# GpSimd's waiting product moved to the end of its tick, and a first set of loads sent ahead, in a Mamba pair with FFN

## The diff under test

In a tick whose dBu product is the first of four (the one that waits for a sum of y) GpSimd issues this product after all else of the tick; in the other ticks it stays first. At the start the loads are sent in another order, with a semaphore of its own for the five weight loads of the first front (`s_w_first`); its x is sent ahead of them. TensorE and VectorE wait for these only, and the exponential of A and the scaling wait moves to the tick of the projection to B and C. In the first front alone, odd channel blocks put their taps into `dd` and not `tmp4`.

```diff
+        def tap_place(c, b):
+            return dd[:, :, :, :].rearrange("p a w t -> p (a w) t") if early(c, 0) and b % 2 else tmp4
...
-            for q in (1, 0):
+            load_x(0)
+            load_small(0, *small[0], s_w_first)
             for q in range(NQ):
...
+                load_small(q, *small[3], s_w_first)
+                sp.dma_start(conv_bs[:, q, :], conv_b[q]).then_inc(s_w_first, 16)
...
+            load_small(1, *small[0], s_w_small)
+            load_x(1)
...
         def _(pe):
-            pe.wait_ge(s_prep, 1)
-            pe.wait_ge(s_w_small, 16 * (2 * 8 + 3))
+            pe.wait_ge(s_w_first, 16 * 5)
...
                 def xproj():
                     j = job("P")
+                    if early(c, 0):
+                        pe.wait_ge(s_prep, 1)
+                        pe.wait_ge(s_w_small, 16 * 14)
...
         def _(act):
-            act.wait_ge(s_w_small, 16 * (2 * 8 + 3))
-            nc.scalar.activation(a_neg[:, :, :, :], a_neg[:, :, :, :], ACT.Exp).then_inc(s_a, 1)
-            act.wait_ge(s_prep, 1)
+            act.wait_ge(s_conv_w, 1)
...
                     if ks[0] == 0:
                         act.wait_ge(s_halo, n + 1)
-                        if not (early(c, 0) and b == 0):
-                            act.wait_ge(s_conv, n)
+                        if not (early(c, 0) and b < 2):
+                            act.wait_ge(s_conv, n - 1 if early(c, 0) else n)
...
+                        if k == P_TICK and early(c, 0):
+                            weights_exp()
...
                 for k in range(UNITS):
-                    if "scan" in parts and k + LEAD < UNITS:
-                        dbu_of(u, k + LEAD, early(c, 1) and hh == 0)
-                    if "front" in parts and k + LEAD >= UNITS:
-                        dbu_of(un, k + LEAD - UNITS, early(c, 0))
+                    def next_dbu():
+                        if "scan" in parts and k + LEAD < UNITS:
+                            dbu_of(u, k + LEAD, early(c, 1) and hh == 0)
+                        if "front" in parts and k + LEAD >= UNITS:
+                            dbu_of(un, k + LEAD - UNITS, early(c, 0))
+                    waits_for_sum = (k + LEAD) % BLK == 0
+                    if not waits_for_sum:
+                        next_dbu()
...
+                    if waits_for_sum:
+                        next_dbu()
...
         def _(dve):
-            dve.wait_ge(s_w_small, 16 * (2 * 8 + 3))
+            dve.wait_ge(s_w_first, 16 * 5)
+            nc.vector.tensor_scalar(conv_ws[:, :, :, :], conv_ws[:, :, :, :], 0.5, None, ALU.mult)
+            nc.vector.tensor_scalar(conv_bs[:, :, :], conv_bs[:, :, :], 0.5, None, ALU.mult).then_inc(s_conv_w, 1)
+            dve.wait_ge(s_w_small, 16 * 14)
             nc.vector.tensor_scalar(in_w[:, :, :, DI:], in_w[:, :, :, DI:], 0.5, None, ALU.mult)
```

More of the change, by code:

```diff
@@ L246, in mamba_pair_ffn_kernel @@
         s_w_small = sem("small_weights_loaded")
+        s_w_first = sem("first_weights_loaded")
+        s_conv_w = sem("conv_weights_scaled")
         s_prep = sem("small_weights_scaled")
@@ L341, in _, with load_x, load_small @@
             ]
-            for q in (1, 0):
+            def load_x(q):
                 sp.dma_start(x_in[:, q, :, :], xT[q, :, 0:T].rearrange("(k p) t -> p k t", p=P)).then_inc(s_x[q], 16)
+            def load_small(q, dst, src, how, signal):
+                sp.dma_start(dst[:, q, :, :], src[q].rearrange(how, p=P)).then_inc(signal, 16)
+            load_x(0)
+            load_small(0, *small[0], s_w_first)
             for q in range(NQ):
-                for dst, src, how in small:
-                    sp.dma_start(dst[:, q, :, :], src[q].rearrange(how, p=P)).then_inc(s_w_small, 16)
+                load_small(q, *small[3], s_w_first)
+                sp.dma_start(conv_bs[:, q, :], conv_b[q]).then_inc(s_w_first, 16)
+            load_small(0, *small[1], s_w_small)
+            for q in range(NQ):
                 sp.dma_start(dt_w[HP * q:HP * q + R, :], dt_wT[q]).then_inc(s_w_small, 16)
-                for dst, src in ((conv_bs, conv_b), (dt_bs, dt_b), (d_skip, Dp)):
+                for dst, src in ((dt_bs, dt_b), (d_skip, Dp)):
                     sp.dma_start(dst[:, q, :], src[q]).then_inc(s_w_small, 16)
             sp.dma_start(a_neg[:, :, :, :], A_log).then_inc(s_w_small, 16)
+            load_small(1, *small[0], s_w_small)
+            load_x(1)
+            load_small(1, *small[1], s_w_small)
+            for q in range(NQ):
+                load_small(q, *small[2], s_w_small)
             sp.dma_start(ident[:, :], ident_in).then_inc(s_w_small, 16)
@@ L666, in taps @@
                     n = 4 * un + b
+                    place = tap_place(c, b)
                     if ks[0] == 0:
                         act.wait_ge(s_halo, n + 1)
-                        if not (early(c, 0) and b == 0):
-                            act.wait_ge(s_conv, n)
+                        if not (early(c, 0) and b < 2):
+                            act.wait_ge(s_conv, n - 1 if early(c, 0) else n)
                         if b == 0 and not early(c, 0):
@@ L673, in taps @@
                     for k in ks:
-                        nc.scalar.activation(tmp4[:, k, :], xh[:, b % 2, k:k + T], ACT.Identity,
+                        nc.scalar.activation(place[:, k, :], xh[:, b % 2, k:k + T], ACT.Identity,
                                              bias=conv_bs[:, qn, b:b + 1] if k == TAPS - 1 else 0.0,
@@ L685, in xc_tanh, with weights_exp @@
                     nc.scalar.activation(xc[:, qn, b, :], xc[:, qn, b, :], ACT.Identity, bias=1.0).then_inc(s_xth1, 1)
+                def weights_exp():
+                    act.wait_ge(s_w_small, 16 * 14)
+                    nc.scalar.activation(a_neg[:, :, :, :], a_neg[:, :, :, :], ACT.Exp).then_inc(s_a, 1)
+                    act.wait_ge(s_prep, 1)
                 def dt_b_c_out():
@@ L851, in conv_add @@
                     pool.wait_ge(s_taps, TAPS * (n + 1))
-                    nc.gpsimd.tensor_tensor(tmp4[:, 0:2, :], tmp4[:, 0:2, :], tmp4[:, 2:4, :], ALU.add).then_inc(s_pairs, 1)
+                    place = tap_place(c, b)
+                    nc.gpsimd.tensor_tensor(place[:, 0:2, :], place[:, 0:2, :], place[:, 2:4, :], ALU.add).then_inc(s_pairs, 1)
                     pool.wait_ge(s_pairs, n + 1)
-                    nc.gpsimd.tensor_tensor(xh[:, b % 2, 0:T], tmp4[:, 0, :], tmp4[:, 1, :], ALU.add).then_inc(s_conv, 1)
+                    nc.gpsimd.tensor_tensor(xh[:, b % 2, 0:T], place[:, 0, :], place[:, 1, :], ALU.add).then_inc(s_conv, 1)
                 def xc_silu(b):
@@ L920, in _ @@
         def _(dve):
-            dve.wait_ge(s_w_small, 16 * (2 * 8 + 3))
+            dve.wait_ge(s_w_first, 16 * 5)
+            nc.vector.tensor_scalar(conv_ws[:, :, :, :], conv_ws[:, :, :, :], 0.5, None, ALU.mult)
+            nc.vector.tensor_scalar(conv_bs[:, :, :], conv_bs[:, :, :], 0.5, None, ALU.mult).then_inc(s_conv_w, 1)
+            dve.wait_ge(s_w_small, 16 * 14)
             nc.vector.tensor_scalar(in_w[:, :, :, DI:], in_w[:, :, :, DI:], 0.5, None, ALU.mult)
-            nc.vector.tensor_scalar(conv_ws[:, :, :, :], conv_ws[:, :, :, :], 0.5, None, ALU.mult)
-            nc.vector.tensor_scalar(conv_bs[:, :, :], conv_bs[:, :, :], 0.5, None, ALU.mult)
             dve.wait_ge(s_a, 1)
```

## The computation

```python
xz = einsum('bld,ed->ble', x, in_w);  xh, z = split(xz, 2)
xc = silu(causal_conv4(xh, conv_w) + conv_b)
dt, B, C = split(einsum('bld,ed->ble', xc, xproj_w), [32, 48])
delta = softplus(dt @ dt_w.T + dt_b);  A = -exp(A_log)
dA = exp(delta[..., None] * A);  dBu = delta[..., None] * B[:, :, None, :] * xc[..., None]
h = h * dA_t + dBu_t;  y_t = einsum('bds,bs->bd', h, C_t)      # over 8192 steps
y = (y + xc * D) * silu(z);  out = y @ out_w.T
x = layernorm(x + concat(out1, out2))
x = layernorm(x + (silu(x @ w_gate.T) * (x @ w_up.T)) @ w_down.T)
```

## Baseline

| | |
|---|---|
| median of 3 runs | 4575.74 us (4570.12 to 4575.94) |
| profiled execution | 4564.77 us, span 4563.0 us |
| VectorE busy | 4212.9 us, 92% of the span |
| GpSimd busy | 4006.5 us, 88% |
| TensorE busy (matmul) | 3715.8 us, 81% |
| ScalarE busy | 2929.8 us, 64% |
| VectorE busy from 400 to 1400 us | 972.65 of 1000 us |
| GpSimd busy from 400 to 1400 us | 935.14 of 1000 us |
| GpSimd, dBu (line 840), 1024 times | 2365 ns each; idle ahead of them 228.8 us, of which 146.9 us ended by the sum of y |

### One profiled run, no edit

How to read it: one execution, slowest core, us unless ns; L and a number is a source line. 1 busy time by engine, 2 the same in 40 slices (tenths; PEclk the granted TensorE clock), 3 DMA queues, 4 the chain that set the end, 5 groups by cost and what they waited for, 6 DMA issues and landing times.

```text
span 4563.0 us, 61238 instructions
## 1 busy us (share of the span) xinstructions
PE 3715.8 (81%) x14592; PEld 2078.7 (46%) x14592; DVE 4212.9 (92%) x4445; ACT 2929.8 (64%) x6242; POOL 4006.5 (88%) x2284
## 2 busy tenths in 40 slices
PE   2445888888888888888889888888988888888888
PEld 0112544444445454544445454445545454444566
DVE  2999999999999999999999999999999999999951
ACT  4656666676676676667667666667666666766531
POOL 4889999999999999999999999999999999999841
PEclk7667999999999999999999999999989999999999
DMA  3544556445455544555554455554545565454532
GB/s 119 161 146 123 164 158 178 148 131 152 144 169 161 171 143 129 160 151 169 166 162 139 140 148 157 166 165 148 150 132 160 155 176 158 133 155 135 166 101 80
DMA packets 332575, 680.82 MB, mean 149 GB/s; under 512 B 87104, under 2 KB 88384, under 8 KB 332160
## 3 DMA queue, kind: packets, MB, share of 16 engines
q1 hardware_dynamic: 332160, 676.19, 50.8%
HBM read 583.58 MB, written 92.27 MB: 148 GB/s over the span
## 4 chain that ended last, share of the span: by engine, by line
DVE 33%; POOL 19%; PE 19%; issue 15%; ACT 7%; SPq 2%; DMA 2%; DVEq 1%; ACTq 0%; POOLq 0%
PE misc L488 16%; DVE dA L968 14%; DVE states L978 11%; POOL states L840 10%; POOL tmp L852 4%; PE y L488 4%; ACT dA L651 3%; DVE states L968 2%; DVE hid L1000 2%; POOL xc L859 1%; POOL xh L854 1%; DVE misc L1014 1%; SPq L421 1%; ACT tmp L674 1%; DMA dd_rep<-dd_scratch 1%
## 5 line engine op out<-in xcount | busy, mean ns | idle before, releaser
L840 POOL TENSOR_TENSOR states<-dd_rep,b_rep 128x1024 f32<-128x1024 f32 x1024 | 2407.2, 2365 | 228.8 <-PE y L488 146.9
L968 DVE TENSOR_TENSOR_SCAN dA<-dA,carry,states 128x512 f32<-128x512 f32 x1856 | 2344.5, 1277 | 76.3 <-ACT dA L651 73.0
L651 ACT ACTIVATE dA<-dd_rep,a_neg 128x512 f32<-128x512 f32 x2048 | 1329.4, 682 | 809.1 <-DVE states L978 737.1
L488 PE MATMUL misc<-xnT,gate_up_w 128*128 128x256 f32 x6144 | 1432.1, 391 | 69.5 <-ACT xnT L744 56.8
L488 PEld LDWEIGHTS misc<-xnT,gate_up_w 128*128 128x128 f32 x6144 | 1176.9, 195 | 437.6 <-issue 251.2
L978 DVE TENSOR_TENSOR states<-dA,c_rep 128x1024 f32<-128x1024 f32 x928 | 1117.7, 1204 | 0.2 <-ACT carry L631 0.2
L488 PE MATMUL y<-states,fold 128*32 128x512 f32 x4096 | 619.8, 732 | 524.7 <-DVE states L978 524.5
L488 PE MATMUL misc<-down_w,hid 128*128 128x512 f32 x1536 | 687.0, 594 | 0.8 <-DVE xn L945 0.8
L488 PE MATMUL misc<-x_in,in_w 128*128 128x512 f32 x1024 | 522.4, 635 | 80.7 <-DVE xn L945 52.7
L488 PEld LDWEIGHTS y<-states,fold 128*32 128x32 f32 x4096 | 123.1, 124 | 905.0 <-issue 620.2
L488 PEld LDWEIGHTS misc<-down_w,hid 128*128 128x128 f32 x1536 | 289.2, 190 | 367.2 <-issue 360.7
(11 more groups left out here) (65 smaller groups left out, 3326.9 us busy)
## 6 DMA issues: line engine op xcount, KB each, us to landing
dd_rep<-dd_scratch SPq DMA_DIRECT2D x4096, 64.0 KB, 2.0
gate_up_w<-gu_scratch SPq DMA_DIRECT2D x384, 512.0 KB, 4.5
dd_scratch<-dd SPq DMA_DIRECT2D x128, 512.0 KB, 5.5
b_rep<-bc_scratch SPq DMA_DIRECT2D x256, 128.0 KB, 2.9
c_rep<-bc_scratch SPq DMA_DIRECT2D x256, 128.0 KB, 3.1
x_in<-xT_dram SPq DMA_DIRECT2D x32, 512.0 KB, 4.4
res<-x_dram SPq DMA_DIRECT2D x16, 1024.0 KB, 6.3
out_dram<-xn SPq DMA_DIRECT2D x32, 512.0 KB, 3.6
```

Source lines behind the costliest of these rows:

```text
L488: return nc.tensor.matmul(out_, lhsT, rhs, start=(k == 0), stop=(k == n - 1), skip_group_check=True)
L651: nc.scalar.activation(dA[:, k % 2, j, :], dd_rep[:, r, 0, :], ACT.Exp, scale=a_neg[:, hh, BLK * b + r, 2 * p + j:2 * p + j + 1]).then_inc ...
L840: nc.gpsimd.tensor_tensor(states[:, k % SLOTS, :, :], dd_rep[:, r, 1, :].unsqueeze(1).broadcast_to([P, 2, T]), b_rep[:, 2 * p:2 * p + 2, : ...
L968: last = nc.vector.tensor_tensor_scan(h, dA[:, k % 2, j, :], states[:, k % SLOTS, j, :], carry[:, hh, BLK * b + r, n1:n1 + 1], ALU.mult, A ...
```

## On the chip

About level: a run takes 0.43% less time than it did.

The changed kernel takes 4555.43 us (median of 6 runs, 4547.73 to 4559.46) against 4573.61 us before in the same comparison: a ratio of 0.9957, 95% interval 0.9944 to 0.997, or 18 to 20 us faster. The profiled execution took 4548.91 us, with a span of 4547.1 us.

The account below looks back on a forecast made before the run. VectorE was taken as the limit, about 97% busy from 400 to 4200 us and waiting mainly for ScalarE's exponentials. From 4575.7 us, 25 for the steady part and 12 for the start gave about 4539 us, range 4500 to 4567.

Parts of the forecast that it names:

- The start: First loads: TensorE waits for six loads, not all small ones, and begins at about 9 us, not 20.00; 11 us gained.
- The second set of temporaries: First front: a second set of temporaries moves only one pair of taps forward, about 1 us.
- dBu in time: GpSimd's dBu, up to 6 us later, still in time, running two units ahead; if too late, about 4625 us (slower: 0.05).
- The steady part: GpSimd's wait for y filled with ready work; gating and tap sums 1 to 2 us earlier per half; 25 us in all.

## Afterwards

### Why the prediction was right in its direction and too large in one term

The prediction was 4539 us, 37 us faster than before, and the kernel came out at 4555.43 us, 18 us faster, inside the range. Below, a tick is one of the 32 steps of a half, in which VectorE scans one unit; first and second halves are those of a chunk.

- **The start, 12 us predicted.** Right. The chain ran from the small loads through TensorE to the first taps. TensorE started at 8.79 instead of 20.00 us, and VectorE's first tick of the second half stood 10.5 us earlier in the trace. With the new start alone the kernel took 4560.38 us against 4573.0 (ratio 0.9977, 95% interval 0.9966 to 0.9987, or 6 to 16 us).
- **The second set of temporaries, 1 of these 12 us.** From the first tap to the projection to B and C it was 32.2 us before (24.43 to 56.61) and 31.3 us after (13.13 to 44.47), 0.8 us less. No run separates it from the loads.
- **dBu in time.** Right in the steady part. The work ahead of dBu moves its end later: that of unit 24 ends 5.5 us after VectorE's tick 22 begins, before 0.3 us ahead of it (median; in second halves it moved by 7.2 us, more than the 6 predicted). VectorE didn't wait for GpSimd once between 400 and 4200 us. It does wait at its very first scan, for 5.09 us, as the first dBu now stands behind the last delta. By the second half 1.2 us of that are left: VectorE begins it at 224.32 us, and with the new start and the old order at 223.14 us.
- **The steady part, 25 us predicted.** This is the term that was mis-sized. The new order alone took 4562.7 us against 4573.0, so it is worth about 10 us (5 to 14; ratio 0.9979). The step that failed was that work stands ready to fill GpSimd's wait, so that GpSimd reaches its gating product and its sums of the convolution's taps 1 to 2 us earlier in each half. In the two traces, relative to VectorE's ticks, the gating product of tick 5 came 2.0 us earlier in first halves, but 0.2 us in second ones. The first tap sum came 2.8 and 2.5 us earlier, but only because dBu, 2.4 us long, now follows it in the same tick; when both were done GpSimd was 0.5 and 0.2 us ahead. The second and third tap sums came 0.3 us later in first halves and 0.1 to 0.2 us earlier in second ones.

Where GpSimd's freed time went: between 400 and 4200 us its waits for y and for the transfers fell by 158.6 us, and three others rose by 153.5.

1. *The work put into the wait waits itself.* The prediction took the delta operations as ready. They need a factor from VectorE, and GpSimd, freed of y, ran up to that: the wait for y went from 113.7 to 15.7 us, that for the factor from 53.5 to 180.0. The trace before showed it in the very half that the prediction looked at: dBu waited there for B until 2106.01 us, and VectorE finished the factor of the delta behind it only at 2108.10 us. So nothing stood ready there. The last delta of a half ends 2.78 us after VectorE's tick 30 begins, before and after. In that tick the move works against itself: the first dBu of the next half used to be made while VectorE finished the factor, and now it comes after the delta (its end is at +4.9 us, before at -0.2). This last point is read from the traces; no run undid it alone.
2. *ScalarE's taps.* In each first half GpSimd came to the first tap sum, in tick 6, before ScalarE had made the taps. It waited 18.8 us for them in 14 halves, where before it didn't wait. That took most of the 2.0 us that it had won there.
3. *The tanh behind tick 8.* There GpSimd needs ScalarE's first tanh, which waits for TensorE's second output projection. In the timelines of TensorE and ScalarE of the kernel after:

```profile
2119.60 1.92 PE L507 MATMUL y<-states,fold 128*32 128x512 f32 x16 [0.93 <-DVE states L1016]
2121.45 1.98 PE L507 MATMUL misc<-x_in,in_w 128*128 128x512 f32 x4
2123.27 3.62 PE L507 MATMUL misc<-out_w,xc 128*128 128x256 f32 x16
2126.73 3.60 PE L507 MATMUL misc<-down_w,hid 128*128 128x512 f32 x8
2130.16 3.62 PE L507 MATMUL misc<-out_w,xc 128*128 128x256 f32 x16
```

```profile
2133.82 0.63 ACT L704 ACTIVATE xc<-xh 128x512 f32<-128x512 f32 x1 [1.97 <-PE misc L507]
```

TensorE works in one go from a product of VectorE at 2119.60 to the end of the second output projection at 2133.8 us, and the tanh starts then. GpSimd's lead shortens nothing in that. Of the lead of this change only 8.2 us were lost here in all (the wait rose from 3.4 to 11.6 us), as little was left of it, but more lead would have been lost too. With 2.3 us of GpSimd's work left out in each half just ahead of this point, its wait for the tanh grew by 1.8 us a half and the kernel gained 18 to 19 us; with the same left out just behind it, 43 to 47 us. With the last third of a down projection moved from ahead of the second output projection to behind it, the wait of the first variant shrank from 62.6 to 0.5 us, and it gained 25 us more. But the move gained 20 to 23 us without anything left out, so these 25 us are mostly its own. That it also releases lead shows in second halves alone: there the 2.3 us left out shorten a half by 0.6 us without the move and by 2.1 us with it (means of 14 halves, one trace each).

So the measured 18 us have two causes of about the same size. The start gained about 12 us, as predicted (12.6 us alone), and the order about 10 us rather than 25 (10.3 us alone), as GpSimd comes to its tap sums only 0.5 and 0.2 us ahead instead of 1 to 2. Most of what it won it spends in the wait for VectorE's factor of delta, 126.5 of 158.6 us. The two alone sum to 23 us, and within their intervals that is the 18 to 20 us of both; which of them is the larger is not shown. Nor is it shown in which waits of VectorE the 10 us of the order lie.

### What to carry to other kernels

Before filling a wait with other work, ask what that work waits for: if it hangs on an engine that gets no earlier, the wait only changes its name, and an engine's waits listed by what ended them, before and after, tell it. Then follow the freed engine to the next place where it meets another one; only lead that passes that place counts. A product that merely trades places with a sum makes that sum early without making the engine early, so measure the lead where both are done. And where all engines wait for one set of loads at the start, split it by first use: what leads the chain goes first, and the rest may land later.

### What the runs showed beside

Equal executions of the kernel before lay between 4562.45 and 4579.52 us (18 runs), about 0.2% to either side. One trace of each kernel can't show a term of 10 us in such a spread: the trace of the new order alone ended only 4.5 us earlier than that of the kernel before (spans of 4558.5 and 4563.0 us), while its 11 runs put it 10 us ahead. And leaving out the same 2.3 us of work in each half, on an engine with 88% busy time, gained 18 to 19 us in tick 7 and 43 to 47 us in tick 11: its place, four ticks sooner or later, decided what it was worth.
